# Normalising the next sequence's input at slots 48 to 51 instead of 53 to 56

## The chip, the cores and the metric

The kernel runs on one core of a Trainium2 chip. The metric is the device time of one launch in microseconds (us), the median of several executions. The core's engines are named as in its profile: PE (TensorE, matmul) with PEld (its weight loads), DVE (VectorE), ACT (ScalarE), POOL (GpSimd) and SP (SyncE, which here issues the DMAs).

## The reference

One transformer layer over 16 sequences of 512 rows and 512 columns, in float32:

```
x = x + layernorm(attn(layernorm(x)))     # 16 heads of 32, low-rank q, k, v, ALiBi slopes, causal softmax, Wo
x = x + layernorm(ffn(layernorm(x)))      # fp4 weights, 512 -> 2*1408, silu(gate)*up, 1408 -> 512, rms norm
```

What the change touches is the first `layernorm(x)`, `(x - mean) / sqrt(var + 1e-5)` by row. It is computed for the next sequence while the present one is still in attention.

## The kernel before, in words

**Steps.** `step(t, att, ffn, nxt)` is written out for each engine. Step `t` runs the attention of sequence `t` beside the FFN of sequence `t-1`. Step 0 has attention alone, beside the decoding of the fp4 weights; step 16 has the FFN alone. `nxt` is true in steps 0 to 14: these also normalise the input of sequence `t+1`.

**Slots.** The attention of a step is cut into 64 slots. Every engine walks through the same list `SLOTS` and does in each slot the pieces that bear its number. A slot is only a place in an engine's own order: engines meet at semaphores alone, and each engine works strictly in its own order. Slots 0 to 40 hold the row-maximum tiles; slots 41 to 63 hold two score tiles `e` each: PE computes `transposed(e)`, ACT takes the exponential (L803), POOL clears the part above the diagonal for every fourth tile (`keep_causal(s)`, L1417), and PE then multiplies group `s` of four tiles by the values (`values(s)`, L619), for which it waits for `keep_causal(s)`. In between PE does a few products of the FFN (`run`, L411).

**The moved piece.** `x[t+1]` lies in `xin` as float32. At slot 45 DVE takes its moments (L857) and asks for the reciprocal root; at slot 47 POOL computes it (`power(t, "ln1", ...)`, L1241). From slot `LN1_NORM` on, DVE does one block of 128 rows in each of four slots: wait for `rs`, normalise in place (L868), write the high half as float16 (L1215) and the low half (L1217). I call these blocks N0 to N3. Their results go to `early` (N0) and `xin` (N1 to N3). SP transposes them into `xt` (`x_transposed`, L1524), for which it waits for `values(14)` and for the output rows 0 to 2; the next step's first projection waits for `xt`.

**The FFN's output rows**, 128 at a time (`i` = 0 to 3), pass through DVE and POOL within the same slots: DVE `y_copy(i)` (L1048), `y_moments(i)` (L857 to L1061), POOL `power(t, "lo", ..., i)` (L1241), DVE `y_norm(i)` (L1067, L1070), POOL `y_add(i)` (L1360), then SP stores the rows. `down_done(i)` is 43, 47, 57 and 64, so these fall in slots `down_done(i)` + 1, 2, 3, 4 and 5. `o_split(g)` (L1000, L1002) splits an attention output that ACT's `o_copy(g)` (L722) copied.

Within a slot DVE does `o_split`, then the `y_` pieces, then the moved piece; POOL does `keep_causal`, then `power(.., "ln1")`, then `y_add` and `power(.., "lo", ..)`. Written out, from the constants:

```
slot   DVE before        DVE after               POOL (both)
47     y_norm0           y_norm0                 power ln1
48     y_copy1           y_copy1,    N0          keep 7, y_add0
49     y_moments1        y_moments1, N1
50     o_split1          o_split1,   N2          keep 8, power lo1
51     y_norm1           y_norm1,    N3
52                                               keep 9, y_add1
53     N0
54     N1                                        keep 10
55     N2
56     N3                                        keep 11
58     o_split2, y_copy2 o_split2, y_copy2       keep 12
```

In step 0 there are no `y_` pieces; DVE has weight units (`unit(u)`, L935) in these slots instead.

Of the kernel before, what the change touches and what calls it, by code (L numbers as in the profile page):

```python
# [64 lines left out]
LN_SUMS, LN_SPLIT, LN_ROWS, LN_COPY = (16, 41), (16, 42), (19, 43), (20, 44)  # L65
LN2 = 0.6931471805599453

LN1_SLOT, LN1_POWER, LN1_NORM = 45, 47, 53

# [1548 lines left out]
```

## Time and profile before

| | |
|---|---|
| median of 3 runs | 2369.24 us (2367.47 to 2370.56) |
| the profiled execution's own time | 2369.24 us |
| its span in the profile | 2367.5 us |
| mean granted clock of TensorE | 0.988 of full speed |
| busy PE, DVE, ACT, POOL | 2304.5, 1649.7, 1346.4, 683.7 us |

Read it so: PE is busy for nearly the whole span and has some 63 us free in all. A busy time is the union of the instructions' spans. What another engine does matters only where PE comes to wait for it. Step 1 covers about 140 to 280 us and a step lasts about 140.6 us; steps 1 to 14 are alike.

### The profile page before, as it was taken

The numbers are of one execution on the slowest core, as the hardware profiler recorded it, in microseconds if no ns is written. First come the engines' busy times: TensorE is split into PE (matmuls) and PEld (weight loads), VectorE is DVE, ScalarE is ACT, GpSimd is POOL, SyncE is SP. The second block draws the span as 40 slices with busy tenths as digits, with TensorE's granted clock in tenths as the row PEclk, the third lists the DMA queues.
The fourth block names the chain that finished last, engine by engine and source line by source line (L and its number), as shares of the span: only waits on it lengthen the run. The fifth ranks groups of instructions, "written<-read, shape, count | busy, mean of one in ns | idle before, by whom it ended". The sixth has DMA issues, their size and how long they took to land.

```text
span 2367.5 us, 37627 instructions
## 1 busy us (share of the span) xinstructions
PE 2304.5 (97%) x12590; PEld 1041.4 (44%) x12590; DVE 1649.7 (70%) x4461; ACT 1346.4 (57%) x3749; POOL 683.7 (29%) x948
## 2 busy tenths in 40 slices
PE   7699999999999999999999999999999999999988
PEld 3344444444444444444444444444444444444433
DVE  7867677667767767776776767766776776777443
ACT  4847466474745647466574746647475564746610
POOL 7522323122231313323132232312223131332312
PEclk8799999999999999999999999999999999999989
DMA  6030221403122130221303022140312204022000
GB/s 154 20 78 13 72 54 38 89 20 73 36 66 60 36 91 19 58 51 49 77 20 96 13 72 54 38 89 19 70 39 64 63 33 92 21 57 52 28 10 18
DMA packets 162591, 124.50 MB, mean 53 GB/s; under 512 B 85967, under 2 KB 136271, under 8 KB 162383
## 3 DMA queue, kind: packets, MB, share of 16 engines
q1 hardware_dynamic: 161534, 121.32, 20.7%
q8 instruction: 99, 1.62, 0.3%
q10 hardware_dynamic: 864, 0.79, 0.2%
q14 instruction: 94, 0.77, 0.1%
HBM read 38.42 MB, written 16.78 MB: 23 GB/s over the span
## 4 chain that ended last, share of the span: by engine, by line
PE 89%; DVE 4%; ACT 2%; issue 2%; POOL 1%; DMA 1%; SPq 0%; POOLq 0%; DVEq 0%; ACTq 0%
PE dense L411 66%; PE psO L619 6%; PE psO L411 4%; PE score L605 4%; PE low L588 3%; PE score L588 3%; DVE st_ln L857 1%; PE low L605 1%; ACT arena L803 1%; PE low L509 1%; POOL rs_ln L1241 1%; PE score L509 1%; ACT score L729 1%; POOL arena L1417 0%; PE dense L426 0%
## 5 line engine op out<-in xcount | busy, mean ns | idle before, releaser
L411 PE MATMUL dense<-arena,wgu 128*128 128x512 f16 x3872 | 922.8, 379 | 0.9 <-DVE arena L959 0.9
L411 PEld LDWEIGHTS dense<-arena,wgu 128*128 128x128 f16 x3872 | 374.9, 97 | 399.9 <-issue 9.7
L411 PE MATMUL dense<-wdn,arena 128*128 128x512 f16 x2048 | 517.4, 379 | 2.6 <-POOL arena L1354 2.6
L1354 POOL TENSOR_TENSOR arena<-late,arena 128x512 f16<-128x512 f32 x176 | 203.3, 1155 | 846.2 <-DVE arena L995 635.8
L1170 DVE CUSTOM_DVE_ANT_0 low<-low,mmax 128x128 f32<-128x128 f32 (+3 forms) x672 | 278.6, 435 | 209.6 <-PE low L588 209.3
L729 ACT ACTIVATE low<-low,ncol 128x128 f32<-128x128 f32 (+3 forms) x672 | 300.4, 447 | 117.3 <-DVE ncol L1170 108.7
L803 ACT ACTIVATE arena<-score 128x512 f32<-128x512 f32 (+3 forms) x672 | 280.1, 438 | 140.6 <-PE score L605 140.2
L729 ACT ACTIVATE score<-score,ncol 128x384 f32<-128x384 f32 x352 | 214.2, 609 | 143.2 <-DVE ncol L1170 142.5
L411 PEld LDWEIGHTS dense<-wdn,arena 128*128 128x128 f16 x2048 | 192.5, 98 | 180.9 <-issue 9.3
L1170 DVE CUSTOM_DVE_ANT_0 score<-score,mmax 128x384 f32<-128x384 f32 x352 | 214.5, 648 | 73.8 <-PE score L588 70.4
L1417 POOL TENSOR_SCALAR_AFFINE_SELECT arena<-arena 128x512 f32<-128x512 f32 x240 | 169.8, 707 | 255.5 <-ACT arena L803 255.5
L605 PE MATMUL score<-qst,kst 128*128 128x512 f16 (+3 forms) x784 | 217.7, 304 | 2.4 <-ACT arena L803 2.3
L619 PE MATMUL psO<-arena 128*32 128x512 f32 (+3 forms) x1920 | 178.1, 443 | 6.6 <-POOL arena L1417 4.4
L588 PE MATMUL low<-kst,qst 125*128 125x128 f16 (+3 forms) x672 | 155.4, 277 | 9.7 <-ACT low L729 9.4
L972 DVE SCALAR_TENSOR_TENSOR late<-late,dense 128x512 f32<-128x512 f32 x176 | 120.6, 685 | 53.5 <-ACT late L713 53.5
L713 ACT ACTIVATE late<-dense,gate_scale 128x512 f32<-128x512 f32 x176 | 119.7, 680 | 60.4 <-POOL arena L1354 32.5
L803 ACT ACTIVATE arena<-low 128x384 f32<-128x384 f32 (+3 forms) x240 | 102.8, 428 | 82.3 <-PE low L605 81.5
L980 DVE SCALAR_TENSOR_TENSOR late<-late,h_scale,dense 128x512 f32<-128x512 f32 x176 | 131.1, 745 | 24.8 <-PE dense L411 24.6
L1170 DVE DVE_READ_ACCUMULATOR2_ANT ncol<- 128x1 f32 x1024 | 145.6, 142 | 0.0
L729 ACT ACTIVATION_READ_ACCUMULATOR low<-low,ncol 128x1 f32 x672 | 133.6, 199 | 0.0
L1241 POOL TENSOR_TENSOR rs_ln<-ve_ln,half 128x4 f32<-128x4 f32 x48 | 48.9, 1019 | 289.2 <-DVE ve_ln L965 284.2
L411 PE MATMUL dense<-wo,arena 128*128 128x512 f16 x576 | 129.7, 379 | 0.0
(212 smaller groups left out, 2776.5 us busy)
## 6 DMA issues: line engine op xcount, KB each, us to landing
qst<-arena SPq DMA_DIRECT2D x384, 64.0 KB, 2.1
kst<-arena SPq DMA_DIRECT2D x186, 128.0 KB, 2.6
xin<-x SPq DMA_DIRECT2D x16, 1024.0 KB, 5.4
late<-x SPq DMA_DIRECT2D x64, 256.0 KB, 2.8
out<-late SPq DMA_DIRECT2D x64, 256.0 KB, 2.0
qst<-mrow SPq DMA_DIRECT2D x96, 8.0 KB, 1.9
wgu<-wo_t SPq DMA_DIRECT2D x1, 1024.0 KB, 13.3
wgu<-wq_down SPq DMA_DIRECT2D x1, 768.0 KB, 4.7
```

Source lines behind the costliest of these rows:

```text
L411: ins = nc.tensor.matmul(dst, w, a, start=first and k == 0, stop=last and k == len(tt) - 1)
L588: nc.tensor.matmul(mx_bank(k)[:, 0:P * (i + 1)], qst[0:P - 3, h, P * i:P * i + P], kst[0:P - 3, h, 0:P * (i + 1)], start=True, stop=True). ...
L605: ins = nc.tensor.matmul(st_bank(e)[:, 0:wide], kst[:, h, P * kt:P * kt + P], qst[:, h, P * kt:L], start=True, stop=True)
L619: ins = nc.tensor.matmul(psO[HD * a:HD * a + HD, P * kt:L], v[:, kt, HD * (HG * g + a):HD * (HG * g + a) + HD], prob_of(s)[:, a, 0:wide], ...
L713: nc.scalar.activation(tb[:, m % 2, :], bank(t, n)[:, :], ACT.Tanh, scale=gate_scale[:, m:m + 1]).then_inc(sem["tanh"], 1)
L729: nc.scalar.activation(mx_bank(k)[:, 0:wide], mx_bank(k)[:, 0:wide], ACT.Exp, scale=-1.0, bias=ncol[:, k:k + 1], accum_out=scol[:, k:k + 1 ...
L803: nc.scalar.activation(prob_of(e // HG)[:, e % HG, 0:wide], st_bank(e)[:, 0:wide], ACT.Exp, scale=1.0 / S_SCORE, **({"bias": steep_bias[:, ...
L972: nc.vector.scalar_tensor_tensor(tb[:, m % 2, :], tb[:, m % 2, :], 1.0, bank(t, n)[:, :], ALU.add, ALU.mult).then_inc(sem["freev"], 1)
L980: nc.vector.scalar_tensor_tensor(tb[:, m % 2, :], tb[:, m % 2, :], h_scale[:, m:m + 1], bank(t, n)[:, :], ALU.mult, ALU.mult).then_inc(sem ...
L1170: nc.vector.tensor_tensor_reduce(out=mx_bank(k)[:, 0:wide], in0=mx_bank(k)[:, 0:wide], in1=mmax[:, L - wide:L], scale=-1.0 / S_SCORE, scal ...
L1354: nc.gpsimd.tensor_tensor(ht[:, 1, m, :], tb[:, m % 2, :], ht[:, 0, m, :], ALU.subtract).then_inc(sem["hl"], 1)
L1417: nc.gpsimd.affine_select(out=diagonal, in_=diagonal, compare_op=ALU.is_ge, fill=0.0, base=0, pattern=[[0, HG], [1, P]], channel_multiplie ...
```

## The change

The constant that says from which slot on DVE normalises the next input goes from 53 to 48. The moments (slot 45) and the reciprocal root (slot 47) stay.

```diff
-LN1_SLOT, LN1_POWER, LN1_NORM = 45, 47, 53
+LN1_SLOT, LN1_POWER, LN1_NORM = 45, 47, 48
```

## Rows read from the trace of the kernel before

**Rows 1.** The page, part 1: busy time, share of the span, instructions.

```profile
PE 2304.5 (97%) x12590; PEld 1041.4 (44%) x12590; DVE 1649.7 (70%) x4461; ACT 1346.4 (57%) x3749; POOL 683.7 (29%) x948
```

**Rows 2.** Busy time by window: slots 42 to 63, steps 1 and 13.

```profile
248.50:280.20 31.70, 31.64 (x219) 12.17 (x217) 24.65 (x53) 16.72 (x47) 14.75 (x18) 1.00 0.17 53
1936.20:1967.90 31.70, 31.64 (x218) 12.25 (x216) 24.70 (x54) 16.80 (x47) 14.74 (x18) 1.00 0.16 52
```

**Rows 3.** Waits, 180 to 2150 us: who for whom, total, times, longest.

```profile
PEld psO L619 <- POOL arena L1417: 13.5, 28, 0.6
```

**Rows 4.** Timeline of DVE in step 1: start, duration, line, tile.

```profile
256.65 0.68 DVE L1048 TENSOR_TENSOR late<-dense,down_row 128x512 f32<-128x512 f32 x1
...
259.21 0.36 DVE L1061 SCALAR_TENSOR_TENSOR ve_lo<-mv_lo,ve_lo 128x1 f32<-128x1 f32 x1
259.92 0.43 DVE L1000 TENSOR_SCALAR arena<-oc 128x512 f16<-128x512 f32 x1 [0.34 <-ACT oc L722]
...
260.99 0.58 DVE L1067 SCALAR_TENSOR_TENSOR ve_lo<-mv_lo,rs_lo,ve_ln 128x1 f32<-128x1 f32 x1
...
262.07 0.54 DVE L868 TENSOR_SCALAR xin<-xin,mv_ln,rs_ln 128x512 f32<-128x512 f32 x1
262.64 1.38 DVE L1215 TENSOR_SCALAR early<-xin 128x512 f16<-128x512 f32 x1
264.06 1.00 DVE L1217 SCALAR_TENSOR_TENSOR early<-xin,early 128x512 f16<-128x512 f32 x1
264.98 0.54 DVE L868 TENSOR_SCALAR xin<-xin,mv_ln,rs_ln 128x512 f32<-128x512 f32 x1
...
266.94 0.53 DVE L868 TENSOR_SCALAR xin<-xin,mv_ln,rs_ln 128x512 f32<-128x512 f32 x1
...
268.58 0.54 DVE L868 TENSOR_SCALAR xin<-xin,mv_ln,rs_ln 128x512 f32<-128x512 f32 x1
...
272.62 0.69 DVE L857 BATCH_NORM_STATS2 st_lo<-late 128x6 f32<-128x512 f32 x1
...
274.06 0.16 DVE L1061 SCALAR_TENSOR_TENSOR ve_lo<-mv_lo,ve_lo 128x1 f32<-128x1 f32 x1
```

**Rows 5.** Timeline of POOL in the same stretch.

```profile
256.11 1.02 POOL L1241 TENSOR_TENSOR rs_ln<-ve_ln,half 128x4 f32<-128x4 f32 x1 [2.53 <-DVE ve_ln L965]
...
257.70 1.27 POOL L1360 TENSOR_TENSOR late<-late 128x512 f32<-128x512 f32 x1
258.92 0.64 POOL L1417 TENSOR_SCALAR_AFFINE_SELECT arena<-arena 128x512 f32<-128x512 f32 x1
259.66 0.72 POOL L1241 TENSOR_TENSOR rs_lo<-ve_lo,half 128x1 f32<-128x1 f32 x1
260.72 0.84 POOL L1417 TENSOR_SCALAR_AFFINE_SELECT arena<-arena 128x512 f32<-128x512 f32 x1 [0.34 <-ACT arena L803]
262.24 1.50 POOL L1360 TENSOR_TENSOR late<-late 128x512 f32<-128x512 f32 x1 [0.68 <-DVE late L1070]
263.69 0.83 POOL L1417 TENSOR_SCALAR_AFFINE_SELECT arena<-arena 128x512 f32<-128x512 f32 x1
```

**Rows 6.** Timeline of PE: the value products of groups 9 and 10.

```profile
263.25 0.85 PE L619 MATMUL psO<-arena 128*32 128x384 f32 x8
...
265.65 0.64 PE L619 MATMUL psO<-arena 128*32 128x256 f32 x8
```

**Rows 7.** Timeline of SP's DMA queue: the first transpose of step 1.

```profile
278.35 1.28 SPq L1524 DMA_TRANSPOSE arena<-early  x1
```

**Rows 8.** Busy time by window around two gaps of PE; the eighth figure is PEclk.

```profile
117.60:120.40 2.80, 0.04 (x4) 0.04 (x7) 1.75 (x3) 1.48 (x4) 2.76 (x4) 1.00 0.01 3
121.80:125.00 3.20, 3.20 (x15) 1.09 (x14) 1.99 (x3) 2.40 (x6) 2.86 (x4) 0.50 0.00 0
2329.40:2336.00 6.60, 3.98 (x20) 1.86 (x20) 1.17 (x2) 0.00 (x0) 1.15 (x1) 1.00 0.01 2
```

**Rows 9.** Busy time by window: the last slots of step 0.

```profile
120.00:140.00 20.00, 16.35 (x130) 7.39 (x131) 15.96 (x23) 14.22 (x38) 11.86 (x14) 0.91 0.16 53
```

## The prediction

> **What bounds the kernel now.** I read the page's busy times first. PE works for 97% of the span [rows 1], so nothing is to be had from another engine unless PE waits for it, and every new wait of PE is paid in full. The next view is the busy time by window over slots 42 to 63, where the change lies: 31.64 of 31.70 us in step 1, the same in step 13 [rows 2]. PE has 0.06 us to spare there, in every step alike; DVE is busy for some 24.7 of the 31.7. Then the waits: between 180 and 2150 us what PE waited for POOL's diagonal clearing is at most 0.6 us at a time, on the side of the weight loads [rows 3]. So the order in these slots is balanced to about a microsecond, and the question is which work the moved blocks push back. For that I read the timelines of DVE, POOL and PE side by side.
>
> **The change part by part.** It adds and removes no instruction. Four blocks of three DVE instructions move up past `y_moments1`, `o_split1` and `y_norm1`. No DMA is issued in them.
>
> *Where the blocks stand now.* N0 to N3 run from 262.07 us on [rows 4], and the first reader, SP's transpose, comes at 278.35 [rows 7], because it waits for `values(14)`. The input is ready some eight microseconds too early as it is; having it earlier buys nothing. Behind the blocks DVE runs `o_split2`, for which ACT delivers late; no PE wait of this stretch ends on DVE [rows 2, 3]. The gain is 0.
>
> *What is pushed back.* N0 now stands ahead of `y_moments1`, N1 ahead of `o_split1`, N2 ahead of `y_norm1`. Behind these wait POOL's instructions, in POOL's own fixed order: `power lo1` waits for `y_moments1` and stands ahead of `keep 9`; `y_add1` waits for `y_norm1` and stands ahead of `keep 10`. PE waits for both keeps. So a late `y_norm1`, on which PE itself does not depend, holds PE up through POOL's queue.
>
> *The sum for step 1*, on the clock of the trace before:
>
> - `y_copy1` ends at 256.65 + 0.68 = 257.33 [rows 4]. The reciprocal root is there at 256.11 + 1.02 = 257.13 [rows 5], so N0 doesn't wait for it.
> - N0 takes 2.91 us, from 262.07 to 264.98 [rows 4], against 1.64 for N2 (266.94 to 268.58). I take 2.91, because N0 will again run beside a `y_add` and a keep of POOL (257.70 and 258.92 [rows 5]) as it does now (262.24, 263.69). It ends at 260.24.
> - `y_moments1` takes 1.60 where POOL is still (272.62 to 274.06 + 0.16 [rows 4]) and took 2.24 in its old place (257.33 to 259.21 + 0.36). After N0 POOL will be waiting for it, so 1.60: it ends at 261.84.
> - `power lo1` starts 0.09 us later and takes 0.72 [rows 5]: 262.65. `keep 9` takes 0.84: 263.49. PE wanted it at 263.25 [rows 6]: a first wait of about 0.3 us.
> - N1 takes 1.96 (264.98 to 266.94): 263.80. `o_split1` takes 1.07 (259.92 to 260.99): 264.87. N2 takes 1.64: 266.51. From the start of `y_norm1` to the start of `y_add1` it is 1.25 (260.99 to 262.24 [rows 4, 5]): 267.76.
> - From the start of `y_add1` to the end of `keep 10` it is 2.28 (262.24 to 263.69 + 0.83 [rows 5]): 270.04.
> - PE wanted `keep 10` at 265.65 [rows 6]. With 0.05 us for the semaphore it goes on at about 270.1, so 4.4 us late in all, nearly all of it in one wait of about 4 us.
>
> What is late next: `keep 11` and all later POOL work have their inputs by then; N3 falls beside `y_add1`; the store of row block 1 and the load behind it go out about 5 us later, and their buffers are wanted only in slot 58 and in the next step. Nothing catches up, because PE has no slack there [rows 2]. Fourteen steps (1 to 14; step 15 has no next input) give 14 x 4.4 = 62 us.
>
> *Its bounds.* If POOL's nearness cost nothing, N0 and N1 would take 1.64 each, `y_add` 1.27 and the keep 0.64 [rows 4, 5]: 1.27 + 0.32 + 0.23 + 0.19 = 2.0 less, so 2.4 a step and 34 us. If N0, N1 and N2 all took 2.91 and `y_moments1` its 2.24: 0.95 + 1.27 + 0.64 = 2.9 more, so 7.3 a step and 102 us.
>
> The rows show that N0 is slow exactly where POOL works: L1215 takes 1.38 us while `y_add1` runs from 262.24, and `y_add1` itself takes 1.50 instead of 1.27 [rows 4, 5]. The Trainium skill, SBUF — State Buffer, section "Who interferes with whom", says that the two engines share one pair of ports under an exclusive lock, and that the one that comes second stands still for the other's whole instruction. By that rule N0's three instructions would each wait for one of POOL's in the new place (the end of `keep 7`, `y_add0`, `keep 8`), and I would reckon some 3.2 us for it, 0.3 more a step than the row gives. The trace agrees with the rule in kind: L1215 ends 0.28 us after `y_add1` does.
>
> *The clock.* In step 0 PE stood still for 2.8 us, and its clock, 1.00 in the gap, was at 0.50 (1.2 GHz, the lower of its two levels) from 121.8 to 125.0 [rows 8]. At the lower level PE needs about twice as long for its columns, so 3.2 us of it cost some 1.6. But another gap, of 2.6 us late in the kernel, was followed by no fall: the window that holds it and four microseconds of dense work behind it has 1.00 [rows 8]. The new gap of about 4 us is longer than both, with dense work ahead of it. I take a fall in half of the steps: 14 x 0.5 x 1.6 = 11 us; bounds 0 and 14 x 1.6 = 22.
>
> *Step 0.* Here no `y_` piece and no `y_add` stands behind the blocks; they go ahead of `unit(25)`, `o_split1` and later units, whose banks PE wants three units on. DVE stands still for part of this stretch (busy 15.96 of 20 us [rows 9]), which takes up part of the shift. I take 1 us of loss; from 3.6 of gain (all that PE is free of there, 20 - 16.35) to 4 of loss.
>
> *Sum.* 62 + 11 + 1 = 74 us. The profiled execution took 2369.24 us, its span and 1.7 around it, which is also the median: 2369 + 74 = 2443 us, 3.1% slower.
>
> **The rivals.**
>
> *The clock falls after every gap.* Same place, 22 instead of 11 us: 2369 + 62 + 22 + 1 = 2454. For it, the new gap is longer than the one of 2.8 us that a fall did follow; against it, the other gap of rows 8.
>
> *The blocks run without hindrance.* If DVE wins the start against POOL each time, the low bound of the sum holds: 2369 + 34 + 1 = 2404, or up to 2415 with falls of the clock. Against it, N0's 2.91 in the rows.
>
> *POOL does not hold PE up, no change:* 2369. It needs `y_norm1` to be ready by about 263.2, i.e. at most 1.1 us later than now: the slack of `keep 10` is 265.65 - 264.52. But three blocks stand ahead of it, 4.9 us even at 1.64 each, and DVE idled for only some 0.4 us there. It decides only if the change doesn't delay `y_norm1`.
>
> *Faster.* The blocks leave the stretch from 262 to 270.8 us, in which DVE is without a pause. If something that PE waits for stood behind them there, PE would gain it: at most 0.06 us a step [rows 2] and the 3.6 us of step 0 [rows 9], so 2369 - 0.8 - 3.6 = 2365. It needs POOL's holding-up to be nil as well.
>
> **How the numbers follow.** The forecast, gaps of about 4.4 us with the clock falling now and then, 0.60; falling every time, 0.22; unhindered blocks, 0.12; no change, 0.04; faster, 0.02. The range goes from the low bound with little of the clock, 2404, to about 2485: the high bound 2369 + 102 = 2471 with 14 us for the clock and step 0. What lies beyond both ends I put at under 2 in 10. A change of under 0.2% (5 us) is no change here. Faster 0.02, same 0.04, slower 0.94.
>
> **What would show it.** In the profile after: PE's waits gain a line `psO L619 <- POOL L1417`, about 14 times some 4 us, and a few tenths before `values(9)`; the busy time of PE in slots 42 to 63 falls short of the window by 4 to 5 us; POOL shows `y_add1` about 5.5 us later than before, next to `y_norm1`; `keep 10` follows it directly; the step lasts about 145 us and some instead of 140.6. N0 lies at 2.9 to 3.2 us. The clock is below 1.00 in some of the steps. The forecast is wrong if POOL reaches `keep 10` in time, if PE makes up its wait later in the step, or if the clock falls for much longer than the 3.2 us of rows 8.

## The result and the profile after

| | before | after |
|---|---|---|
| median | 2368.40 us (4 runs) | 2448.57 us (2447.31 to 2451.41, 4 runs) |
| span of the profiled execution | 2367.5 us | 2447.5 us |
| mean granted clock | 0.988 | 0.979 |

The ratio is 1.0339, 95% interval 1.0321 to 1.0356: 80 us slower. The forecast was 2443 us.

The page of the changed kernel, part 1, answers to [rows 1]. The counts of instructions are the same and DVE's busy time is too; PE's share has fallen because the span has grown. PE is busy for 24 us more with the same instructions; the falls of its clock, shown below, account for most of that.

```profile
PE 2328.7 (95%) x12590; PEld 1046.6 (43%) x12590; DVE 1649.6 (67%) x4461; ACT 1347.7 (55%) x3749; POOL 688.5 (28%) x948
```

The waits of the changed kernel between 150 and 2260 us (who for whom, total, times, longest). In the kernel before, this stretch had only tenths of a microsecond, on the weight loads [rows 3]; now PE itself waits for the keeps twice in each of 14 steps, and in all this stretch for nothing else but 0.2 us for a DMA:

```profile
PE psO L619 <- POOL arena L1417: 56.2, 28, 3.8
```

DVE in step 1 of the changed kernel (start, duration, line), answering to [rows 4]. Step 1 lies 2.9 us later by now, which is the loss of step 0. N0 begins at 260.17, `y_moments1` at 263.30, N1 at 264.80, `o_split1` at 266.82, N2 at 267.88, `y_norm1` at 269.52, N3 at 270.23:

```profile
259.57 0.68 DVE L1048 TENSOR_TENSOR late<-dense,down_row 128x512 f32<-128x512 f32 x1
260.17 0.76 DVE L868 TENSOR_SCALAR xin<-xin,mv_ln,rs_ln 128x512 f32<-128x512 f32 x1
260.97 1.37 DVE L1215 TENSOR_SCALAR early<-xin 128x512 f16<-128x512 f32 x1
262.37 1.00 DVE L1217 SCALAR_TENSOR_TENSOR early<-xin,early 128x512 f16<-128x512 f32 x1
263.30 0.68 DVE L857 BATCH_NORM_STATS2 st_lo<-late 128x6 f32<-128x512 f32 x1
...
264.72 0.16 DVE L1061 SCALAR_TENSOR_TENSOR ve_lo<-mv_lo,ve_lo 128x1 f32<-128x1 f32 x1
264.80 0.54 DVE L868 TENSOR_SCALAR xin<-xin,mv_ln,rs_ln 128x512 f32<-128x512 f32 x1
...
266.82 0.42 DVE L1000 TENSOR_SCALAR arena<-oc 128x512 f16<-128x512 f32 x1
...
267.88 0.54 DVE L868 TENSOR_SCALAR xin<-xin,mv_ln,rs_ln 128x512 f32<-128x512 f32 x1
...
269.52 0.21 DVE L1067 SCALAR_TENSOR_TENSOR ve_lo<-mv_lo,rs_lo,ve_ln 128x1 f32<-128x1 f32 x1
...
270.23 0.54 DVE L868 TENSOR_SCALAR xin<-xin,mv_ln,rs_ln 128x512 f32<-128x512 f32 x1
```

POOL beside it, answering to [rows 5]. It stands 2.13 us for `y_moments1` before `power lo1`, and 4.05 us for `y_norm1` before `y_add1`. The last row holds keeps 10 and 11 together; both were ready to run, and both stood behind `y_add1`:

```profile
260.62 1.43 POOL L1360 TENSOR_TENSOR late<-late 128x512 f32<-128x512 f32 x1
262.01 0.82 POOL L1417 TENSOR_SCALAR_AFFINE_SELECT arena<-arena 128x512 f32<-128x512 f32 x1
264.97 0.87 POOL L1241 TENSOR_TENSOR rs_lo<-ve_lo,half 128x1 f32<-128x1 f32 x1 [2.13 <-DVE ve_lo L1061]
265.72 0.63 POOL L1417 TENSOR_SCALAR_AFFINE_SELECT arena<-arena 128x512 f32<-128x512 f32 x1
270.40 1.49 POOL L1360 TENSOR_TENSOR late<-late 128x512 f32<-128x512 f32 x1 [4.05 <-DVE late L1070]
271.85 1.86 POOL L1417 TENSOR_SCALAR_AFFINE_SELECT arena<-arena 128x512 f32<-128x512 f32 x2
```

ACT wrote the last score tile of group 11 at 268.66, 1.74 us before `y_add1` began:

```profile
268.39 0.27 ACT L803 ACTIVATE arena<-low 128x128 f32<-128x128 f32 x1
```

PE's products of groups 9 and 10, answering to [rows 6]:

```profile
266.41 0.85 PE L619 MATMUL psO<-arena 128*32 128x384 f32 x8 [0.17 <-POOL arena L1417]
...
272.72 0.64 PE L619 MATMUL psO<-arena 128*32 128x256 f32 x8 [3.84 <-POOL arena L1417]
```

The start of the load of the next `x` (SP's DMA queue) comes once a step and at the same place of it, so its distance gives the length of a step. Four of the changed kernel, and two of the kernel before:

```profile
676.46 0.39 SPq L1506 DMA_DIRECT2D xin<-x  x1
822.86 0.39 SPq L1506 DMA_DIRECT2D xin<-x  x1
...
1115.77 0.38 SPq L1506 DMA_DIRECT2D xin<-x  x1
1260.55 0.39 SPq L1506 DMA_DIRECT2D xin<-x  x1
```

```profile
657.74 0.39 SPq L1506 DMA_DIRECT2D xin<-x  x1
798.35 0.38 SPq L1506 DMA_DIRECT2D xin<-x  x1
```

Before, a step lasts 140.61 us (798.35 - 657.74). After, most last 146.4 (822.86 - 676.46), and a few 144.78 (1260.55 - 1115.77). The difference between the two kinds is the clock. These are two windows of the changed kernel right behind the gap, one of step 1 and one of a short step; the eighth figure is PEclk. In the same 4.8 us PE gets through 23 products at 0.64 and 35 at 1.00:

```profile
272.70:277.50 4.80, 4.78 (x23) 1.54 (x26) 0.51 (x1) 2.17 (x4) 1.48 (x2) 0.64 0.36 113
1149.70:1154.50 4.80, 4.80 (x35) 2.09 (x36) 0.47 (x1) 3.21 (x7) 1.60 (x2) 1.00 0.35 109
```

### The profile page after: what moved, and what is told of

The parts are those of the page before. It is cut to its first block, busy times and chain, and to the rows that moved or that the text cites. A ratio compares the mean times of both kernels' runs of the same rounds, so it can differ in the third digit from the quotient of the medians.

```text
span 2447.5 us, 37627 instructions
## 1 busy us (share of the span) xinstructions
PE 2328.7 (95%) x12590; PEld 1046.6 (43%) x12590; DVE 1649.6 (67%) x4461; ACT 1347.7 (55%) x3749; POOL 688.5 (28%) x948
## 4 chain that ended last, share of the span: by engine, by line
PE 82%; DVE 11%; issue 2%; ACT 2%; POOL 2%; DMA 0%; SPq 0%; DVEq 0%; POOLq 0%; ACTq 0%
PE dense L411 61%; PE psO L411 4%; PE psO L619 4%; PE score L605 3%; PE low L588 3%; PE score L588 3%; DVE st_ln L857 2%; DVE xin L868 1%; DVE xin L1217 1%; POOL late L1360 1%; DVE early L1215 1%; PE low L605 1%; DVE st_lo L857 1%; DVE late L1048 1%; DVE early L1217 1%
## 5 line engine op out<-in xcount | busy, mean ns | idle before, releaser
L411 PE MATMUL dense<-wdn,arena 128*128 128x512 f16 x2048 | 531.0, 386 | 2.6 <-POOL arena L1354 2.6
L605 PE MATMUL score<-qst,kst 128*128 128x512 f16 (+3 forms) x784 | 223.9, 312 | 2.3 <-ACT arena L803 2.1
L1000 DVE TENSOR_SCALAR arena<-oc 128x512 f16<-128x512 f32 x64 | 27.6, 431 | 179.2 <-ACT oc L722 179.2
```

The lines of the kernel that those rows point to most:

```text
L411: ins = nc.tensor.matmul(dst, w, a, start=first and k == 0, stop=last and k == len(tt) - 1)
L605: ins = nc.tensor.matmul(st_bank(e)[:, 0:wide], kst[:, h, P * kt:P * kt + P], qst[:, h, P * kt:L], start=True, stop=True)
```

## The experiments

The theory: DVE's blocks hold back `y_norm1`, POOL's fixed order turns that into a late `keep 10`, and PE waits. The rivals: the blocks themselves disturb something at their new place; an earlier slot costs by itself; the loss grows with the blocks moved, without slack; the falls of the clock cost nothing.

### `y_add1` out of the way of the keeps

The changed kernel, with one instruction of POOL moved:

```diff
-                            if slot == down_done(i) + 5:
+                            if slot == down_done(i) + (10 if i == 1 else 5):
                                 y_add(i)
```

> The changed kernel with GpSimd's y_add(1) taken out from ahead of keep 10 and put behind keep 11 (slot 57); VectorE's order stays that of the change. If the loss comes through GpSimd's own order (y_norm1 late, y_add1 held, keep 10 behind it), PE's wait of 3.8 us before the value products of group 10 goes away in all 14 steps and with it the falls of the clock; the 0.17 us before group 9 and some 3 us of step 0 stay: 2368 + 14 x 0.2 + 3 = about 2374 us. If the loss comes from the blocks themselves (they disturb GpSimd's or PE's work at their new place, or something else that waits for VectorE), it stays above 2430 us.

Measured: 2375.45 us, ratio to the kernel before 1.0029 (1.0017 to 1.0041). All but some 8 us of the loss is gone, with DVE's order untouched. Between 150 and 2250 us PE's waits for the keeps in this kernel are only the small ones ahead of group 9, in 14 steps:

```profile
PE psO L619 <- POOL arena L1417: 2.4, 14, 0.2
```

POOL in step 1 runs keeps 9 and 10 in one go, and `y_add1`, which still waits for DVE until 270.54, behind keep 11. PE's group 10 starts without a wait:

```profile
265.10 1.67 POOL L1417 TENSOR_SCALAR_AFFINE_SELECT arena<-arena 128x512 f32<-128x512 f32 x2
268.11 0.63 POOL L1417 TENSOR_SCALAR_AFFINE_SELECT arena<-arena 128x512 f32<-128x512 f32 x1 [1.34 <-ACT arena L803]
270.54 1.50 POOL L1360 TENSOR_TENSOR late<-late 128x512 f32<-128x512 f32 x1 [1.80 <-DVE late L1070]
```

```profile
268.19 0.64 PE L619 MATMUL psO<-arena 128*32 128x256 f32 x8
```

A step lasts 140.85 us (660.77 to 801.62 at L1506), 0.24 more than before. So with the blocks at their new place and `y_norm1` as late as in the change, PE loses only these 0.24 us a step; what costs it the rest is POOL's order. Of the 8 us that are left, step 0 has 2.3, and one wait for a DMA has 1.3.

### The gap filled

```diff
+                        if e == 47 and ffn and nxt:
+                            open_job(t, j["D"] + 3)
+                            for _ in range(12):
+                                nc.tensor.matmul(bank(t, j["D"] + 3)[:, :], wdn[:, 0, 0, 0:P], wgu[:, 0, 0:L],
+                                                 start=True, stop=True)
```

> The changed kernel with 12 products of 512 columns that nobody reads, put on PE ahead of its wait for keep 10 in steps 1 to 14 (they go to the dense bank that the next job will clear; about 12 x 0.216 = 2.6 us of the gap of 3.8 us are filled). The output stays the reference's. If the falls of the clock after the gap cost 13 x 1.7 = 22 us of the loss, they go away and it takes 2448 - 22 = about 2427 us. If the falls cost nothing, or come whatever PE does, it takes 2448 us or more.

Measured: 2431.96 us, ratio 1.0269 (1.0255 to 1.0283), so 16.6 us faster than the changed kernel with 168 more products. Here are the filler (L664), the group behind the rest of the gap, and the window behind it, of this kernel, whose later lines are numbered 5 higher:

```profile
268.30 2.75 PE L664 MATMUL dense<-wgu,wdn 128*128 128x512 f16 x12
272.31 0.64 PE L619 MATMUL psO<-arena 128*32 128x256 f32 x8 [1.25 <-POOL arena L1422]
```

```profile
272.30:277.10 4.80, 4.79 (x35) 2.08 (x36) 0.50 (x1) 3.18 (x7) 1.63 (x2) 1.00 0.34 113
```

A step lasts 144.77 us (819.08 - 674.31 at the load of `x`), the short kind, and the clock's records have no fall in steps 1 to 14. One step is an exception: it lasts 146.36 us, with a granted clock of 1.00 and a wait of 1.42 us for a DMA. So the gap itself costs about 4.2 us a step and the clock behind it 1.65. The gain is 16.6 us where some 21 were expected. Besides the wait for the DMA, the last long stretch at 1.2 GHz near the kernel's end differs: 17.1 us with PE busy for 7.88 here, 10.2 us with 3.67 in the changed kernel, which is worth about 2 us (an estimate, half of the difference in busy time).

### How many blocks stand ahead of `y_norm1`

Three kernels, with 51, then 50, then 49 in the last place:

```diff
-LN1_SLOT, LN1_POWER, LN1_NORM = 45, 47, 53
+LN1_SLOT, LN1_POWER, LN1_NORM = 45, 47, 51
```

> The kernel before with the blocks from slot 51 on: they stand behind y_norm1 then, so in steps 1 to 14 VectorE's order is that of before, word for word. By the theory of order: 2368 us, no change. If an earlier slot costs something by itself: about two fifths of the loss, 2400 us.

> Blocks from slot 50 on: N0 alone stands ahead of y_norm1. Worked out on the clock of the trace before: o_split1 ends at 260.99, N0 takes 1.64 to 2.2, so y_add1 starts at about 264.1 and keep 10 ends at 266.4, 0.8 us after PE wants it: 14 x 0.8 = 11 us, 2379 us (2375 to 2388), without falls of the clock. If the loss grew with the number of blocks from the first on (no slack of 1.1 us in between), a third of it: 2395 us.

> Blocks from slot 49 on: N0 and N1 ahead of y_norm1, y_moments1 undisturbed. N0 about 1.96, o_split1 1.07, N1 about 1.7, y_norm1 1.25 from 259.57 on: y_add1 starts at 265.6, keep 10 ends at 267.9, 2.2 us late: 14 x 2.2 = 31 us and 2 of step 0, 2402 us (2397 to 2425, the upper end with falls of the clock). By a loss in proportion to the blocks: two thirds of 80, 2422 us.

Measured (the ratio is to the kernel before on the same chip; a step by the starts of L1506):

| first slot | blocks ahead of `y_norm1` | median | ratio (interval) | a step | more a step |
|---|---|---|---|---|---|
| 51 | 0 | 2372.00 | 1.0020 (1.0010 to 1.0029) | 140.62 | 0.0 |
| 50 | 1 | 2381.99 | 1.0056 (1.0039 to 1.0073) | 141.11 | 0.5 |
| 49 | 2 | 2396.79 | 1.0123 (1.0108 to 1.0138) | 142.43 | 1.8 |
| 48 | 3 | 2448.57 | 1.0339 (1.0321 to 1.0356) | 144.78 or 146.4 | 4.2 or 5.8 |

With 51 the steps are as long as before to 0.02 us, but for one with a wait of 1.2 us for a DMA. Its loss of 4.8 us, where none was expected, lies in the main in step 0: the load of `x` in step 1 starts at 240.45 instead of 235.91. With 50 the time fell within what was expected, but not for the reasons given: a step costs 0.5 us and not 0.8, and step 0, for which nothing was reckoned, costs 5.0 (240.94). With 49 the time is 0.2 us below the range given; a step costs 1.8 us and not 2.2. The first block costs 0.5, the second 1.3 and the third 2.4 us a step, where `y_moments1` is held back too; the first one uses up the slack of 1.1 us. A loss in proportion to the blocks (2395 and 2422 us at 50 and 49) is ruled out. The waits of the kernel with 49, between 150 and 2250 us:

```profile
PE psO L619 <- POOL arena L1417: 24.5, 14, 1.8
```

Its gap of 1.8 us is followed by no fall of the clock in any step.

### The blocks later instead of earlier

```diff
-LN1_SLOT, LN1_POWER, LN1_NORM = 45, 47, 53
+LN1_SLOT, LN1_POWER, LN1_NORM = 45, 47, 57
```

> The kernel before with the blocks four slots later, at 57 to 60. By the same working, on the clock of the trace before: N0 runs early (VectorE is free from 262.2 on), but N1 now stands ahead of y_moments2, and N2 and N3 ahead of y_norm2. o_split2 at 270.83, y_copy2, N1 to 274.4, y_moments2 to 276.0, power lo2 to 276.7, keep 14 to 277.3: 0.75 us after PE's 276.57. N2 and N3 to 279.7, y_norm2 to 280.9, y_add2 to 282.3, keep 15 to 282.9: PE wanted it at 279.83, so about 3.1 us late in all, 14 x 3.1 = 43 us and up to 3 for step 0: 2412 us (2395 to 2430). If only earlier blocks cost something, since later ones stay out of the way of the output rows: 2368 us.

Measured: 2400.39 us, ratio 1.0142 (1.0127 to 1.0157). Later costs as well, through the next output rows: N1 ahead of `y_moments2`, N2 and N3 ahead of `y_norm2`. POOL and PE in step 1 of this kernel:

```profile
277.97 0.87 POOL L1241 TENSOR_TENSOR rs_lo<-ve_lo,half 128x1 f32<-128x1 f32 x1 [3.34 <-DVE ve_lo L1061]
278.73 0.63 POOL L1417 TENSOR_SCALAR_AFFINE_SELECT arena<-arena 128x512 f32<-128x512 f32 x1
282.34 1.26 POOL L1360 TENSOR_TENSOR late<-late 128x512 f32<-128x512 f32 x1 [2.98 <-DVE late L1070]
283.55 0.64 POOL L1417 TENSOR_SCALAR_AFFINE_SELECT arena<-arena 128x512 f32<-128x512 f32 x1
```

```profile
279.41 0.64 PE L619 MATMUL psO<-arena 128*32 128x256 f32 x8 [0.62 <-POOL arena L1417]
284.24 0.42 PE L619 MATMUL psO<-arena 128*32 128x128 f32 x8 [1.50 <-POOL arena L1417]
```

Both waits stand where the working put them, but together they make a step 142.87 us long (809.58 - 666.71), 2.3 more instead of the 3.1 reckoned: from the start of `y_norm2` to that of `y_add2` it took 0.9 instead of 1.2 us, N1 took 1.64 instead of 1.8, and `y_add2` and the keep behind it 1.85 instead of 2.0.

### What makes N0 slow

```diff
-                            if slot == down_done(i) + 5:
+                            if slot == down_done(i) + (8 if i == 0 else 5):
                                 y_add(i)
```

> The changed kernel with GpSimd's y_add(0) at slot 51 instead of 48, behind keep 8 and power lo1, so that it no longer runs beside N0. If N0 takes 2.9 us because GpSimd's addition and keep work at the same time, its L1215 falls from 1.37 to about 0.43 us and N0 to about 2.0 to 2.3; y_add(0) then runs beside N1 and slows that, and stands ahead of keep 9. Net about 0 to 0.7 us a step less: 2438 to 2449 us. If N0 is slow by itself (by writing to the tile early, say), L1215 stays at 1.37 us.

Measured: 2452.29 us, ratio 1.0356 (1.0340 to 1.0371), 3 us outside what was expected. DVE and POOL in step 1 of this kernel; the row at 264.70 is N1's L1217, the one at 268.85 N2's, which runs while POOL is idle:

```profile
259.98 0.77 DVE L868 TENSOR_SCALAR xin<-xin,mv_ln,rs_ln 128x512 f32<-128x512 f32 x1
260.77 0.43 DVE L1215 TENSOR_SCALAR early<-xin 128x512 f16<-128x512 f32 x1
261.24 1.00 DVE L1217 SCALAR_TENSOR_TENSOR early<-xin,early 128x512 f16<-128x512 f32 x1
262.16 0.68 DVE L857 BATCH_NORM_STATS2 st_lo<-late 128x6 f32<-128x512 f32 x1
...
264.70 1.70 DVE L1217 SCALAR_TENSOR_TENSOR xin<-xin 128x512 f16<-128x512 f32 x1
266.32 0.85 DVE L1000 TENSOR_SCALAR arena<-oc 128x512 f16<-128x512 f32 x1
...
268.85 0.69 DVE L1217 SCALAR_TENSOR_TENSOR xin<-xin 128x512 f16<-128x512 f32 x1
```

```profile
260.78 0.92 POOL L1417 TENSOR_SCALAR_AFFINE_SELECT arena<-arena 128x512 f32<-128x512 f32 x1 [0.31 <-ACT arena L803]
...
264.59 1.27 POOL L1360 TENSOR_TENSOR late<-late 128x512 f32<-128x512 f32 x1
```

L1215 fell from 1.37 to 0.43 us, as it should if `y_add0` had held it up, and N0 as a whole from 3.13 to 2.18 (259.98 to 262.16). But N1 and `o_split1` got it back: L1217 1.70 and L1000 0.85 beside `y_add0` and the next keep. So the slowness goes with POOL's instruction and not with the tile. The Trainium skill, SBUF — State Buffer, section "Who interferes with whom", says of two instructions that both need the ports shared by DVE and POOL that the one issued first holds them for its whole instruction, and the other is blocked. The trace agrees: N1's L1217 starts 0.11 us after `y_add0` and ends 0.54 us after it, 1.70 us in all instead of 0.69. No time was gained: a step lasts 146.6 us here and 146.4 in the changed kernel.

### Step 0 alone, and all but step 0

The edit for step 0 alone; for all but step 0 the first new line is `first = LN1_NORM if ffn else 53`:

```diff
+                    first = 53 if ffn else LN1_NORM
-                    if nxt and LN1_NORM <= slot < LN1_NORM + NT:
-                        i = slot - LN1_NORM
+                    if nxt and first <= slot < first + NT:
+                        i = slot - first
```

> The blocks at slot 48 in step 0 alone, at 53 in steps 1 to 14. In the profile after, step 1 begins 2.9 us later than before, so 2368 + 3 = 2371 us, and steps 1 to 14 have no wait for keep 10. If most of the loss were of another kind (of the program's length or of a state that step 0 leaves behind), it would be above 2400 us.

> The changed kernel with the blocks of step 0 left at slot 53; steps 1 to 14 as in the change. It is the other half of the run with step 0 alone, which lost 3.4 us: 2449 - 3 = about 2445 us, each of steps 1 to 14 as long as in the changed kernel.

Measured: 2370.75 us (1.0012, 1.0003 to 1.0021) and 2447.43 us (1.0335, 1.0318 to 1.0352). Step 0 is worth 3.4 us by the first and 1.1 by the second; the rest of the 80 lies in steps 1 to 14. The two differ through the clock. In the second, step 1 begins as early as in the kernel before (235.58), but steps 1, 3 and 5 last 147.3 us, which was not expected: the clock is at 0.50 for 6.8 us in each of them (268.1 to 274.9 in step 1), where it was for 3.4 us in the same steps of the changed kernel. PE's longest wait in this part of step 0, in the changed kernel, is one for a weight unit of DVE that now stands behind three blocks and `o_split1`:

```profile
130.21 0.72 PE L438 MATMUL dense<-id,arena 128*128 128x128 f32 x4 [3.15 <-DVE wdn L935]
```

### The same hold-up, taken out of the kernel before

In step 0 of the kernel before, POOL stood at `power ln1` with `keep 7` behind it:

```profile
117.64 1.05 POOL L1241 TENSOR_TENSOR rs_ln<-ve_ln,half 128x4 f32<-128x4 f32 x1 [4.80 <-DVE ve_ln L965]
```

The root is not wanted before slot 53:

```diff
-LN1_SLOT, LN1_POWER, LN1_NORM = 45, 47, 53
+LN1_SLOT, LN1_POWER, LN1_NORM = 45, 49, 53
```

> The kernel before with GpSimd's reciprocal root for the next input (power ln1) at slot 49 instead of 47, so behind keep 7; the blocks stay at 53. The same mechanism in the kernel before: in step 0 GpSimd stands 4.8 us at power ln1 with keep 7 behind it, PE waits 2.8 us for it and its clock falls after. If that is so, step 0 gets 2.8 us shorter and the fall of 1.6 us goes: 2368 - 4 = about 2364 us; in the other steps some tenths at most. If the wait has another cause, no change, 2368 us.

Measured: 2364.74 us (11 runs), ratio 0.9990 (0.9981 to 0.9999): 2.6 us faster than the kernel before, a small gain but clear of 1, and the fastest kernel of this study. The wait of the kernel before, and the same products with this one:

```profile
120.36 0.42 PE L619 MATMUL psO<-arena 128*32 128x128 f32 x8 [2.79 <-POOL arena L1417]
```

```profile
118.59 0.66 PE L619 MATMUL psO<-arena 128*32 128x128 f32 x8
```

The wait is gone; 0.66 instead of 0.42 us shows PE at its lower clock there. So the fall was not saved: it came at another place and lasted twice as long, as this window shows (eighth figure), against the 3.4 us of the kernel before:

```profile
113.30:120.20 6.90, 6.34 (x32) 3.13 (x33) 5.26 (x13) 3.74 (x8) 3.86 (x5) 0.51 0.02 5
```

Step 0 got only 1.7 us shorter (the load of `x` in step 1 at 234.23 instead of 235.91), not 4.4. Steps 1 to 14 got 0.13 us shorter each (140.48), 1.8 us in all. That the time came out within 1 us of the 2364 expected is luck; the removed wait is not.

## Why the prediction was right, point by point

Of the 80 us measured the sum had 74. The order of events and the path were right; the terms were off in both directions, so part of the closeness is luck. The steps of the sum, with the times of the changed kernel less the 2.92 us by which step 1 starts later:

| | predicted | measured |
|---|---|---|
| N0 ends | 260.24 | 260.38 |
| `y_moments1` ends | 261.84 | 261.96 |
| `keep 9` ends | 263.49 | 263.43 |
| N1 ends | 263.80 | 263.90 |
| `o_split1` ends | 264.87 | 264.96 |
| N2 ends | 266.51 | 266.60 |
| `y_add1` starts | 267.76 | 267.48 |
| group 10 on PE starts | 270.1 | 269.80 |

- **No gain from an earlier input**: right. The transposes still follow the values and the output rows; no wait of PE in steps 1 to 14 got shorter.
- **The path through POOL's order**: right, and shown: with `y_add1` moved and DVE's order left, the loss went from 80 to 8 us.
- **Size of the gap**: 4.4 predicted, 4.17 measured (144.78 - 140.61); 14 of them are 58 us instead of 62. The term that was too large is `y_norm1`, 0.9 instead of 1.25 us up to the start of `y_add1`: its small first instruction took 0.21 and not 0.58. The rows had the reason: the 0.58 us ran beside keep 9, from 260.99 to 261.57, while keep 9 ended at 261.56 [rows 4, 5]. In the change POOL stands idle there, because it waits for this very `y_norm1`, just as the sum had said for `y_moments1`. It runs 64 times in each of the two kernels. The 46 times that a keep of POOL was running when it began, it took 0.57 to 0.59 us and ended 0.01 us after the keep; the 82 other times it took 0.21 or 0.22.
- **The clock**: mis-sized. A fall in half of the steps was taken, 11 us; it came in 12 of 14, at 1.65 us each and about 1 more in step 14, where it lasted 6.8 us (steps with such a fall are 147.3 us long in the kernel with step 0 left as before), so 21 us. The rival "after every gap" (2454) was as near as the forecast. That it is the gap that brings it was shown by filling it.
- **Step 0**: 1 us taken, 2.9 measured (2.3 to 3.5 in the four other kernels with this step 0), within its bounds (a gain of 3.6 to a loss of 4). DVE's blocks ran beside POOL's weight units there and were slow, and one unit came 3.15 us late.
- 58 + 21 + 3 = 82 us against the measured 80. Near the kernel's end the clock is at 0.50 for 13.7 us before, with PE busy for 7.13, and for 10.2 us after, with 3.67; that gives back about 1.7 us (an estimate, half of the difference in busy time).
- The rivals "unhindered blocks" (2404), "no change" and "faster" fell with the first profile. N0 took 3.13 us in step 1, between the row's 2.91 and the 3.2 that came out of the lock.

## What to carry to other kernels

When work moves up on an engine that isn't the bottleneck, look at what it now stands ahead of, and then at the fixed order of the engine that waits for that: here two instructions that PE never reads held up one that it does. The slack of that one (1.1 us) against the blocks put ahead of it decides, not how busy the engines are. In a hand-written order, an instruction nobody is in a hurry for should stand behind the ones that the bottleneck waits for.

## What the runs showed of the hardware

- A gap of 3.8 us in otherwise dense work of PE was followed by a fall of its clock to 1.2 GHz in 12 of 14 steps and by none in 2, in one and the same execution, where the steps are alike but for their times; gaps of 1.8 us (first slot 49), and of 1.25 us behind 2.75 us of filler, were followed by none. The fall lasted 3.4 us in 11 of the 12 steps. Unread products in the gap were worth 16.6 us here.
- Taking one of POOL's instructions away from beside DVE's did not make the stretch shorter: the 0.95 us that N0 gained came back in N1 and `o_split1`.
- An instruction of DVE on 128x1 values took 0.57 to 0.59 us when a keep of POOL was running as it began, and 0.21 or 0.22 us else (128 cases). A duration read from a row holds only where the other engine does the same as in the row.
- What stays open: in step 0 the loss does not go with the number of blocks. Until step 1 it is 4.5 us with first slot 51, 5.0 with 50, 1.4 with 49 and 2.9 with 48. The clock has a part in it: its mean from 112 to 152 us was 0.96 before, and 0.79, 0.87, 0.96 and 0.83 in these four. The placing of the blocks among the weight units changes there too, and no run took the two apart.
